# A feed-forward matmul piece moved between the scores and the values in every attention slot

### What does this kernel compute?

```python
def attn_layer(x, Wqkv, qs, ksc, Wo):
    ...
    q = l2norm(q) * qs
    k = l2norm(k) * ksc
    ...                                    # rotary, q * cos * scale + rotate_half(q) * sin * scale
    out = local_attention(q, k, v)         # softmax over 64 keys of each window of 32 queries
    return out.transpose(0, 2, 1, 3).reshape(b, n, INNER) @ Wo

def ffn_layer(x, g, bln, W1, b1, W2, b2):
    mu = x.mean(-1, keepdims=True)
    var = ((x - mu) ** 2).mean(-1, keepdims=True)
    xn = (x - mu) / jnp.sqrt(var + 1e-05) * g + bln
    a, gate = jnp.split(xn @ W1 + b1, 2, -1)
    return a * jax.nn.gelu(gate, approximate=False) @ W2 + b2
for i in range(DEPTH):
    x = attn_layer(shift_tokens(x), ...) + x
    x = ffn_layer(shift_tokens(x), ...) + x
```

### Which lines change?

On TensorE, in the slots with k = 2, the scores stand ahead of the second up projection (part 0), which so comes between scores and values; in the slots with k = 3 the down projection becomes part 0 and stands between scores and values, and part 1 is empty. On VectorE, in the slots with k = 2, the gate product of the second up projection comes behind the subtraction of the maxima. Besides, the mask matmuls, the two halves of the scores and of `turn_p`, and the v projection are cut into calls of their own: the mask no longer stands behind the wait for the kept q and k, and the halves of scores and `turn_p` each wait for their own half.

```diff
+            def mask(n, j):
                 G = n * NB + j
                 pe.wait_ge(resid, BASE + G - 1)
                 pe.wait_ge(less, BASE + 2 * G)
-                pe.wait_ge(qk_kept, BASE + 4 * G + 4)
...
+            def scores(n, j, a):
+
+                G = n * NB + j
+                pe.wait_ge(qk_kept, BASE + 4 * G + 3 + a)
...
-                elif part == 1:
-                    mlp_down(M, t)
+                elif part == 0:
+                    mlp_down(M, t, 0, FC)
...
                 if behind:
-                    turn_p(nc_, jc, body)
-                if body and k != 2:
-                    scores(n, j)
+                    turn_p(nc_, jc, 0, body)
+                    turn_p(nc_, jc, 1, body)
+                if body:
+                    mask(n, j)
+                    scores(n, j, 0)
+                    scores(n, j, 1)
                 if feed:
...
                     mlp(k, M, t, 0)
-                if body and k == 2:
-                    scores(n, j)
                 if behind:
-                    values(nc_, jc)
+                    values(nc_, jc, 0)
+                    values(nc_, jc, 1)
...
                 if ahead:
                     norms(na, ja)
-                if feed:
+                if feed and k != 2:
                     mlp(k, M, bm, t, 0)
                 if body:
                     subtract(n, j)
+                if feed and k == 2:
+                    mlp(k, M, bm, t, 0)
```

More of the change, by code:

```diff
@@ L939, in project_k, with project_v @@
                     product(pb[:, c, :], j, IN + c * 512).then_inc(proj_k, 1)
-            def project_v(n, j, ahead):
+            def project_v(n, j, c, ahead):
                 G = n * NB + j
[L943 to L947, removed]
+                if ahead:
+                    pe.wait_ge(rot_q, BASE + 2 * G + 3 + c)
+                    pe.wait_ge(sq_q, BASE + 2 * G + 3 + c)
+                else:
+                    pe.wait_ge(v_kept, BASE + 2 * G)
+                product(pa[:, c, :], j, 2 * IN + c * 512).then_inc(proj_v, 1)
             def turn_qk(n, j, part):
@@ L962, in turn_qk @@
                     mm.then_inc(qk_turned, 1)
-            def scores(n, j):
+            def mask(n, j):
                 G = n * NB + j
@@ L967, in scores @@
                 pe.wait_ge(less, BASE + 2 * G)
-                pe.wait_ge(qk_kept, BASE + 4 * G + 4)
-                if j % 2 == 0 and j > 0:
-                    pe.wait_ge(k_halo, BASE + NB // 2 * n + j // 2)
                 for s in range(2):
@@ L973, in scores @@
                               skip_group_check=True)
+            def scores(n, j, a):
+                G = n * NB + j
+                pe.wait_ge(qk_kept, BASE + 4 * G + 3 + a)
+                if j % 2 == 0 and j > 0:
+                    pe.wait_ge(k_halo, BASE + NB // 2 * n + j // 2)
                 k0 = (j % 2) * P
-                for p in range(CH):
-                    a, pp = p // 4, p % 4
-                    at = (2 * pp + a) * WIN
+                for pp in range(4):
+                    p, at = 4 * a + pp, (2 * pp + a) * WIN
                     for r in range(QUAD):
@@ L984, in scores, with turn_p @@
                                            start=False, stop=True, skip_group_check=True)
-                mm.then_inc(scored, 1)
-            def turn_p(n, j, turned):
+                if a == 1:
+                    mm.then_inc(scored, 1)
+            def turn_p(n, j, s, turned):
                 C = n * NB + j
@@ L990, in turn_p, with values @@
                 if turned:
-                    pe.wait_ge(qk_kept, BASE + 4 * C + 8)
+                    pe.wait_ge(qk_kept, BASE + 4 * C + 7 + s)
                 else:
                     pe.wait_ge(o_kept, BASE + 2 * C)
[L994 to L1000, removed]
-                C = n * NB + j
[L1002 to L1005, removed]
+                for i in range(4):
+                    mm = pe.transpose(ptr[:, s, i * P:(i + 1) * P],
+                                      pr[:, s, 2 * i:2 * i + 2, :].rearrange("p a k -> p (a k)"), ident[:, :])
+                mm.then_inc(p_turned, 1)
+            def values(n, j, half):
+                C = n * NB + j
+                if half == 0:
+                    pe.wait_ge(p_kept, BASE + 2 * C + 2)
+                    pe.wait_ge(v_placed, BASE + 16 * VROWS * (C + 1))
+                    pe.sem_inc(pe_gate, 1)
+                for r in (2 * half, 2 * half + 1):
                     for pp in range(4):
@@ L1050, in mlp_up, with mlp_down @@
                         .then_inc(f_gate if s else f_a, 1)
-            def mlp_down(M, t):
-                for c in range(FC):
-                    pe.wait_ge(f_u, BASE + FC * M + FC)
+            def mlp_down(M, t, lo, hi):
+                pe.wait_ge(f_u, BASE + FC * M + FC)
+                for c in range(lo, hi):
                     mm = pe.matmul(pb[:, 0, :], w2_s[:, c, :], u[:, c, :], start=(c == 0), stop=(c == FC - 1))
-                mm.then_inc(f_out, 1)
+                if hi == FC:
+                    mm.then_inc(f_out, 1)
             def mlp(k, M, t, part):
@@ L1095, in slot @@
                     turn_qk(n, j, 1)
-                    if not ahead:
-                        pe.wait_ge(v_kept, BASE + 2 * G)
                     if j == 0 and fresh is not None:
                         pe.wait_ge(w_v, BASE + fresh + 1)
-                    project_v(n, j, ahead)
+                    project_v(n, j, 0, ahead)
+                    project_v(n, j, 1, ahead)
                 if behind:
-                    turn_p(nc_, jc, body)
-                if body and k != 2:
-                    scores(n, j)
+                    turn_p(nc_, jc, 0, body)
[4 more added lines that the diff above has]
+                    scores(n, j, 1)
                 if feed:
```

### What does the profiler show before the change?

How to read it: one execution, slowest core, us unless ns; L and a number is a source line. 1 busy time by engine, 2 the same in 40 slices (tenths; PEclk the granted TensorE clock), 3 DMA queues, 4 the chain that set the end, 5 groups by cost and what they waited for, 6 DMA issues and landing times. The chain is left out here.

```text
span 4396.4 us, 153781 instructions
## 1 busy us (share of the span) xinstructions
PE 3789.7 (86%) x66385; PEld 2771.2 (63%) x66640; DVE 3178.1 (72%) x6075; ACT 2597.1 (59%) x4625; POOL 2216.7 (50%) x1128
## 2 busy tenths in 40 slices
PE   3488888558999899998999989999899999899997
PEld 2133333257777777776777767777677777677774
DVE  7466666557777778777777778777777778777774
ACT  2045444445666666666666566666666666666664
POOL 0100000066666666666666666566666667666652
PEclk7599999879999999998999999999999999999998
DMA  2322221023112132121222112312213121111212
GB/s 82 51 37 31 38 39 14 22 63 83 49 51 52 46 83 56 50 53 45 72 63 52 50 45 54 82 50 53 53 48 84 51 55 50 48 50 48 53 50 68
DMA packets 161063, 233.61 MB, mean 53 GB/s; under 512 B 43158, under 2 KB 69396, under 8 KB 158612
## 3 DMA queue, kind: packets, MB, share of 16 engines
q1 hardware_dynamic: 160404, 223.89, 21.1%
HBM read 49.31 MB, written 10.49 MB: 14 GB/s over the span
## 5 line engine op out<-in xcount | busy, mean ns | idle before, releaser
L1562 POOL TENSOR_TENSOR byc<-byc,bys 128x1024 f32<-128x1024 f32 x384 | 915.1, 2386 | 545.7 <-DVE byc L1377 545.5
L1569 POOL TENSOR_TENSOR qkr<-byc,rn 128x1024 f32<-128x1024 f32 x384 | 722.6, 1903 | 421.8 <-DVE rn L648 421.8
L1015 PE MATMUL ptr<-pT,v_win 64*64 64x32 f32 x18432 | 443.8, 222 | 130.3 <-issue 129.9
L1015 PEld LDWEIGHTS ptr<-pT,v_win 64*64 64x64 f32 x18432 | 404.6, 136 | 220.1 <-issue 211.0
L566 DVE TENSOR_REDUCE mx<-p_max 128x1 f32<-128x512 f32 (+3 forms) x768 | 393.7, 553 | 206.5 <-PE p_max L416 161.5
L1585 POOL TENSOR_TENSOR xs_lo<-h_t,xs_hi 64x512 fp32r<-64x512 f32 x96 | 112.7, 1174 | 787.4 <-ACT xs_hi L1248 783.6
L553 ACT ACTIVATE p_t<-p_exp 128x1024 f32<-128x1024 f32 (+1 forms) x320 | 291.7, 938 | 353.7 <-PE p_exp L442 189.9
L1170 ACT ACTIVATE qT<-ptr 128x512 f32<-128x512 f32 x384 | 209.0, 596 | 491.0 <-PE ptr L961 481.0
L1578 POOL TENSOR_TENSOR pr<-pr,rsum 128x1024 f32<-128x1024 f32 x192 | 365.7, 1905 | 234.0 <-DVE rsum L1423 234.0
L1026 PEld LDWEIGHTS psc<-oT,wo_s 128*128 128x128 f32 x3072 | 415.5, 213 | 106.7 <-issue 102.6
L1384 DVE TENSOR_REDUCE ss<-sq 128x16 f32<-128x1024 f32 x384 | 448.2, 1208 | 0.0
(11 more groups left out here) (160 smaller groups left out, 8433.8 us busy)
## 6 DMA issues: line engine op xcount, KB each, us to landing
v_win<-v_s SPq DMA_DIRECT2D x768, 128.0 KB, 2.4
v_win<-v_s SPq DMA_DIRECT2D x768, 64.0 KB, 2.0
q_stack<-qk_parts SPq DMA_DIRECT2D x144, 64.0 KB
k_stack<-qk_parts SPq DMA_DIRECT2D x144, 64.0 KB
wqkv_in<-in_L_ffn_Wqkv SPq DMA_DIRECT2D x6, 1536.0 KB
qk_parts<-parts SPq DMA_DIRECT2D x16, 384.0 KB, 2.9
rot_next<-c_rotary SPq DMA_DIRECT2D x6, 1024.0 KB
fs<-h_t SPq DMA_DIRECT2D x48, 128.0 KB, 2.3
```

Source lines behind the costliest of these rows:

```text
L1015: mm = pe.matmul(ptr[64 * s:64 * s + 64, a, pp * P + W * r:pp * P + W * r + W], v, pT[at:at + 64, s, pp, W * r:W * r + W], start=True, sto ...
L1562: pool.tensor_tensor(byc[:, j % 2, part, :], byc[:, j % 2, part, :], bys[:, part, :], ALU.add).then_inc(added, 1)
L1569: pool.tensor_tensor(qkr[:, part, :].rearrange("p (h s d) -> p h s d", s=2, d=HALF), byc[:, j % 2, part, :].rearrange("p (s h d) -> p h s ...
```

### How fast was the old version?

| | before |
|---|---|
| time, median of 3 (lowest to highest) | 4406.88 us (4396.54 to 4409.22) |
| profiled execution, its own time | 4398.14 us |
| its span | 4396.4 us |
| mean granted TensorE clock | 0.935 |
| TensorE matmul busy | 3789.7 us (86%) |
| TensorE weight load busy | 2771.2 us (63%) |
| VectorE busy | 3178.1 us (72%) |
| ScalarE busy | 2597.1 us (59%) |
| GpSimd busy | 2216.7 us (50%) |

### Faster or slower?

Change in run time: -2.6%.

The changed kernel takes 4290.20 us (median of 4, 4283.37 to 4294.92) against 4404.69 us on the same chip: a ratio of 0.9741, 95% interval 0.9721 to 0.9761.

A forecast was written before the change was run, and what follows sets the result against it. TensorE was taken to bound the kernel where the change acts; -115, +36 and about -25 made about -104 us, so 4303 us, 4235 to 4375 with 8 in 10.

The forecast's parts named there:

- the stops inside the values are its largest holes: TensorE inside the values: it stands waiting for issue for 178 us in 192 slots, its largest idle time.
- The first term: Stops inside the values, slots with k = 2 or 3: nearly all of 110 to 125 us go, -115 us.
- The second term: Wo product in the 48 slots with k = 3 waits for ScalarE's copy: 48 x 0.75 = +36 us.
- The third term: Half-clock stretches, as in the down projection: fewer stops and shorter bursts save a part, about -25 us.
- the mask ahead of its wait and the halved waits bring nothing: Mask and halved waits on TensorE: no gain, since no wait stood there.
- the way to the slower side: Stop only moves into scores or behind values, copy's wait and half-clock Wo product come on top: about 4462 us; slower 0.10.
- The other part of that way: Copy's wait and a Wo product at half the clock come on top: 48 x 0.75 + 48 x 0.4.

### Why was the prediction right?

The main cause is the instruction supply. TensorE's instructions come in transfers of 16 KB, 256 instructions. At the long stops of the kernel before, by its trace, the transfer of a block had started about 1.1 us after TensorE entered the block ahead of it, and TensorE had the new block 3.6 us after that entry (medians). Scores and values go through 512 instructions in some 3.5 us, so the values stood still for 1.4 us on average in the slots in which they followed the scores directly, those with k = 2 and 3. A feed-forward piece of few, long matmuls between the bursts gives the transfer its time: the stops fell from 177.9 to 52.3 us, of a total gain of 114 us. Replacing the scores by long matmuls of about the same duration in the slots with k = 3 of the kernel before, with nothing moved, took the stop there from 1.40 to 0.25 us (one execution, 4352.42 us beside 4405.61), so it is the number of instructions and not late data.

- That TensorE bounds the slots and that the stops inside the values are its largest holes: right. With the up projection's move alone the kernel took 4314.93 us. In the changed kernel the slots with k = 2 are 1.76 us shorter: 1.24 us from the stop and 0.51 us from the clock loss (half of the time at half the granted clock). VectorE's gate product, which moved with the up projection, was not put back by itself; these two leave 0.01 us for it.
- The first term, -115 us for the stops: measured -126, nearly all in the changed slots. In the other slots the stops stayed at 0.44 to 0.50 us.
- The second term, +36 us for the Wo product's wait for ScalarE's copy, was too small: measured +65, 1.42 us a slot instead of 0.75. The 0.75 was taken from a single slot with k = 0; the mean there was 0.24. In the slots with k = 3 ScalarE also takes the next input (1.28 us in the slot looked at), and the norms, VectorE's subtraction, the exponentials and the copy behind them come after it. With the copy put ahead of the exponentials the kernel took 4248.77 us and the wait was 0.80 us, close to the size that was assumed, though in another order.
- The third term, -25 us for half-clock stretches: worked out from the granted clock, the clock loss in the four kinds of slots fell by 36 us. It fell most with k = 2, and with k = 3 part of it only moved: the down projection's busy time went from 167.4 to 137.9 us, the Wo product's, which now stands behind its own wait, from 425.4 to 444.8 us.
- That the mask ahead of its wait and the halved waits bring nothing: right. With both moves undone and these kept the ratio was 0.9998 (0.9977 to 1.0019).
- That the stop might only move, the way to the slower side: it did not. The two moves alone gained 87 and 33 us, and both together 114. The other part of that way came: the longer wait, and a slower Wo product, put there at 48 x 0.4 = 19 us, whose busy time rose by 19.4 us.

The three terms as measured make -126 + 65 - 36 = -97 of the 108 us that the profiled execution lost; of the remaining 11 us some 8 lie in the slots with k = 3 and 5 in those with k = 1 (those with k = 0 took 2 back), and what makes them was not traced. So the mechanism was right and the nearness of 4303 us to the 4290 measured was partly luck: the wait was set 29 us too low, the two gains 11 us each, and the 11 us that were not traced were in no term. The down projection's move is nearly a wash in most of its slots: the median slot with k = 3 went from 17.51 to 17.40 us (the mean from 18.28 to 17.72), since it was bound there by the copy on ScalarE as soon as the stop was gone.

### What carries over to other kernels?

When an engine stops in the middle of a burst of very short instructions and no semaphore stands there, compare the stop's end with the landings of the queue that carries instructions, and its place with the count of instructions. Here two bursts of hundreds of matmuls with weight loads were better kept apart by a piece of few, long ones. Before a piece is moved, look at what it covered where it stood; the copy that it hid has to be moved up on its own engine too, which here was worth a further 41 us. A wait is best sized from the slot in which it will appear, not from a slot of another kind.

### What did the runs show of the hardware that I had not expected?

- The regularity of the instruction supply: stops end 1.24 to 1.53 us (5th to 95th percentile) behind the landing of a 16 KB transfer, in the kernel before as in the changed one. The transfer that ends a long stop started only about 1.1 us (median) after TensorE had entered the block before, although its predecessor had started 10.7 us earlier (median, before): for most of that time nothing was fetched ahead.
- How much of the clock hung on these short stops: in the slots with k = 3 the clock loss was 0.82 us before, 0.47 after, and 0.00 once the copy stood ahead of the exponentials. The Wo product still waited 0.80 us on average then, and in none of these 46 slots did the granted clock fall.
- A small VectorE operation stretched beside GpSimd. In the changed kernel the second step of the norm took 0.19 us in a slot with k = 2 and 1.01 us in the next slot, with k = 3 (VectorE's timeline, then GpSimd's):

```profile
2369.77 0.19 DVE L646 TENSOR_TENSOR nt<-nt,nx 128x32 f32<-128x32 f32 x1
```
```profile
2387.36 1.01 DVE L646 TENSOR_TENSOR nt<-nt,nx 128x32 f32<-128x32 f32 x1
```
```profile
2385.89 2.43 POOL L1596 TENSOR_TENSOR xs_lo<-h_t,xs_hi 64x512 fp32r<-64x512 f32 x2 [0.69 <-ACT xs_hi L1257]
```

It ends at 2388.37, just behind GpSimd's pair at 2388.32. It lies in the chain to the exponentials and so to the copy; in all 20 slots of the changed kernel in which it began during GpSimd's pair it took 1.00 us or more, in the 172 others 0.19 us (median). That GpSimd holds VectorE up here was not tested.
